# q, k, v, attention and wo as one pipeline: wide units between the attention steps

**Profiler page.** How to read it: one execution, slowest core, us unless ns; L and a number is a source line. 1 busy time by engine, 2 the same in 40 slices (tenths; PEclk the granted TensorE clock), 3 DMA queues, 4 the chain that set the end, 5 groups by cost and what they waited for, 6 DMA issues and landing times.

```text
span 1774.3 us, 16590 instructions; the slowest of 8 cores (1757.0 to 1774.3 us)
## 1 busy us (share of the span) xinstructions
PE 1324.4 (75%) x5968; PEld 558.1 (31%) x5968; DVE 909.2 (51%) x921; ACT 500.7 (28%) x592; POOL 147.8 (8%) x156
## 2 busy tenths in 40 slices
PE   2669999999999999898333599795777887774000
PEld 0224444444444444343222333231222222221000
DVE  5995666556665556510444313335455455444655
ACT  1123233232333323154111144343333333331000
POOL 1000000000000000000000000001322233321000
PEclk9889999999999999899555599896999999997555
DMA  5787676666666666940930046375455666541597
GB/s 198 285 301 254 234 252 226 238 235 240 243 230 245 230 246 239 236 73 14 167 58 0 1 142 214 136 232 131 89 137 130 142 143 135 120 124 71 199 261 249
DMA packets 74847, 314.98 MB, mean 178 GB/s; under 512 B 5264, under 2 KB 21696, under 8 KB 57360
## 3 DMA queue, kind: packets, MB, share of 16 engines
q1 hardware_dynamic: 27008, 192.98, 31.4%
q0 software_dynamic: 43280, 95.79, 23.3%
q10 hardware_dynamic: 4480, 25.17, 4.0%
HBM read 291.37 MB, written 56.10 MB: 196 GB/s over the span
## 4 chain that ended last, share of the span: by engine, by line
PE 68%; DVE 16%; DMA 9%; issue 3%; ACT 3%; POOL 0%; DVEq 0%; ACTq 0%; POOLq 0%; SPq 0%
PE PS L205 33%; PE PS L327 7%; PE PS L292 7%; PE PS L348 6%; PE PS L228 5%; DMA AR<-s_sc 4%; PE PS L338 2%; DVE AR L500 2%; DMA AR<-wq 2%; DMA AR<-xoe 2%; PE PS L278 2%; DVE AR L445 1%; DVE AR L517 1%; DVE AR L493 1%; DVE AR L437 1%
## 5 line engine op out<-in xcount | busy, mean ns | idle before, releaser
L205 PE MATMUL PS<-AR 128*128 128x512 bf16 x3072 | 679.4, 385 | 62.2 <-DVE AR L391 62.2
L205 PEld LDWEIGHTS PS<-AR 128*128 128x128 bf16 x3072 | 303.6, 99 | 437.6 <-issue 85.7
L529 ACT ACTIVATE AR<-AR 128x1024 bf16<-128x1024 f32 x96 | 101.5, 1057 | 481.6 <-PE PS L205 416.6
L390 DVE TENSOR_TENSOR AR<-AR 128x1024 bf16<-128x1024 f32 x96 | 117.6, 1225 | 223.4 <-PE PS L205 221.3
L607 ACT ACTIVATE AR<-PS 128x1024 bf16<-128x1024 f32 x128 | 130.9, 1024 | 238.0 <-PE PS L327 238.0
L327 PE MATMUL PS<-AR 128*128 128x512 bf16 x512 | 150.9, 423 | 33.0 <-DVE AR L493 23.8
L348 PE MATMUL PS<-AR 128*128 128x512 bf16 x512 | 113.1, 379 | 17.3 <-ACT AR L607 17.3
L292 PE MATMUL PS<-AR 128*128 128x512 bf16 x512 | 123.7, 386 | 2.6 <-DVE AR L465 1.7
L386 DVE TENSOR_TENSOR AR<-AR 128x1024 f32<-128x1024 f32 x96 | 117.5, 1224 | 9.9 <-DMA AR<-conv_w 1.7
L465 DVE SCALAR_TENSOR_TENSOR AR<-PS,c_projb,AR 128x512 f32<-128x512 f32 x64 | 48.0, 751 | 135.7 <-PE PS L292 98.2
L391 DVE TENSOR_TENSOR AR<-AR 128x1024 bf16<-128x1024 f32 x96 | 116.9, 1218 | 0.0
(11 more groups left out here) (103 smaller groups left out, 979.9 us busy)
## 6 DMA issues: line engine op xcount, KB each, us to landing
AR<-conv_w SPq DMA_DIRECT2D x96, 1536.0 KB, 7.3
AR<-xoe SPq DMA_DIRECT2D x16, 1026.0 KB, 7.5
AR<-xres ACTq DMA_DIRECT2D x16, 1024.0 KB, 6.0
y_sc<-AR SPq DMA_DIRECT2D x32, 512.0 KB, 4.0
AR<-s_sc POOLq DMA_DIRECT2D x16, 1024.0 KB, 10.7
AR<-proj_w POOLq DMA_DIRECT2D x1, 8192.0 KB, 65.5
AR<-up POOLq DMA_DIRECT2D x16, 512.0 KB, 8.6
AR<-down POOLq DMA_DIRECT2D x16, 512.0 KB, 11.2
```

The costliest lines, as they stand in the source:

```text
L205: mm = t.matmul(bank(j), ub[:, gs % 2, k, c, m * 128:(m + 1) * 128], xh[:, 4 * g + k, c, :], start=(g == 0 and k == 0), stop=(g == NG - 1 ...
L390: v.tensor_add(ub[:, gs % 2, :, 1, :], sg, wst[:, b, :, 1, :])
L529: s.activation(ub[:, gs % 2, :, 0, :], wst[:, b, :, 0, :], AF.Copy)
```

**Old kernel.**

| what | before |
|---|---|
| median of 3 runs | 1778.46 us |
| the profiled execution, its time | 1775.86 us |
| its span (slowest core) | 1774.3 us |
| spans of the 8 cores | 1757.0 to 1774.3 us |
| PE busy | 1324.4 us (75%) |
| DVE busy | 909.2 us (51%) |
| ACT busy | 500.7 us (28%) |

**Task.**

```python
x = conv(inputs, conv_w) + conv_b                       # 3 taps, 4096 -> 3 * 1024
q, k, v = split(x, 3)                                   # in blocks of 128 positions
qh, kh, vh = q @ wq + bq, k @ wk + bk, v @ wv + bv      # 16 heads of 64
scores = where(causal, einsum('bqhe,bkhe->bhqk', qh / 8, kh), -1e9)
o = einsum('bhqk,bkhe->bqhe', softmax(scores), vh)
o = (einsum('bqhe,hed->bqd', o, wo) + bo) @ proj_w + proj_b
x = layernorm(inputs + o)
x = layernorm(x + unpermute(gelu(permute(x) @ up) @ down))   # per head of 256 channels
```

**Change tried.** The 48 groups of q, k and v and the 16 of `wo` become one list of 64 units. Nine run first; then each of 17 steps runs a unit, the scores of slot i, a unit, the transposes of slot i-1, a unit, and the product with v of slot i-1 (steps 14 and 16, counted from 0, hold fewer units); the rest follow. The units use banks 6 and 7, and ACT evicts them in the same order. The slots now go through both position halves and both head groups so that a slot needs only units that have run. Scores contract over 64 rows, without the zero-filled copies. Maxima are per head; each head has its own exponential, which also sums its row; one multiplication normalises all heads. The bias of v is added when the output is evicted (four evictions, one per pair of heads), and the product of `bv` with `wo` goes. `wo` is loaded right after the convolution, `proj_w` in four parts while the pipeline runs.

```diff
+UNITS = []
+for tt in range(2):
+    for hg in range(2):
+        UNITS += [("q", hg * 4 + a, tt) for a in range(4)]
+        UNITS += [("k", hg * 4 + a, tt) for a in range(4)]
+        UNITS += [("v", tt * 4 + b, hg) for b in range(4)]
+for tt in range(2):
+    UNITS += [("o", m, tt) for m in range(8)]
+UNIT = {u: i for i, u in enumerate(UNITS)}
+NU = len(UNITS)
+LEAD = 9
+FILL = [(1, 1, 1)] * 13 + [(1, 1, 1), (1, 1, 0), (1, 1, 1), (0, 0, 0)]
...
-    khL = bf(AR, 28672, 8, 1024)
-    khH = bf(AR, 32768, 8, 1024)
-    vh_bf = bf(AR, 36864, 8, 1024)
-    o_bf = bf(AR, 40960, 8, 1024)
-    wo_bf = bf(AR, 16384, 8, 1024)
-    ao_bf = bf(AR, 20480, 8, 1024)
-    pw_bf = bf(AR, 0, 8, 4096)
+    kh_bf = bf(AR, 28672, 8, 1024)
+    vh_bf = bf(AR, 32768, 8, 1024)
+    o_bf = bf(AR, 36864, 8, 1024)
+    wo_bf = bf(AR, 40960, 8, 1024)
+    ao_bf = bf(AR, 45056, 8, 1024)
+    pw_bf = [bf(AR, 0, 8, 1024), bf(AR, 12288, 8, 1024), bf(AR, 4096, 8, 1024), bf(AR, 16384, 8, 1024)]
...
-    p_bf = bf(AR, 49152, 8, 128)
-    pT4 = bf(AR, 49664, 2, 8, 128)
-    pT2 = bf(AR, 49664, 2, 1024)
-    nmx = f32(AR, 50688, 8)
-    ssum8 = f32(AR, 50696, 8)
-    rec8 = f32(AR, 50704, 8)
+    p_bf = bf(AR, 49152, 2, 8, 128)
+    pT = bf(AR, 50176, 2, 8, 128)
+    nmx = f32(AR, 51200, 2, 8)
+    ssum = f32(AR, 51216, 2, 8)
+    rec = f32(AR, 51232, 2, 8)
+    tpbank = PS[:, 4, :].bitcast(BF16)
     psflat = PS[:, :, :].rearrange("p b n -> p (b n)")
-    ptbank = [PS[:, 4, :].bitcast(BF16), PS[:, 7, :].bitcast(BF16)]
...
-        for i in range(48):
-            bk, a, bb = i % 2, (i % 16) // 2, i % 2
-            if i == 0:
-                t.wait_ge(cv_rl, 16)
-                t.wait_ge(ev_dv, 6 * NP)
+        t.wait_ge(cv_rl, 16)
+        t.wait_ge(ev_dv, 6 * NP)
+        def unit(u):
+            kind, a, x = UNITS[u]
+            if u == UNIT["q", 0, 0]:
                 t.wait_ge(wq_ld, 16)
-            if i == 16:
+            if u == UNIT["k", 0, 0]:
                 t.wait_ge(wk_ld, 16)
-            if i == 32:
+            if u == UNIT["v", 0, 0]:
                 t.wait_ge(wv_ld, 16)
-            if i >= 2:
-                t.wait_ge(qkv_ev, i - 1)
+            if u == UNIT["o", 0, 0]:
+                t.wait_ge(wo_ld, 16)
+            if kind == "o":
+                t.wait_ge(o_ev, 8 * x + 8)
+            if u >= 2:
+                t.wait_ge(un_ac, u - 1)
+            fs, ts = slice(a * 128, (a + 1) * 128), slice(x * 512, (x + 1) * 512)
             for k in range(8):
-                if i < 16:
-                    l, r = wq_bf[:, k, a * 128:(a + 1) * 128], qkv_bf[:, k, bb * 512:(bb + 1) * 512]
-                elif i < 32:
-                    l, r = wk_bf[:, k, a * 128:(a + 1) * 128], qkv_bf[:, 8 + k, bb * 512:(bb + 1) * 512]
+                if kind == "q":
+                    l, r = wq_bf[:, k, fs], qkv_bf[:, k, ts]
+                elif kind == "k":
+                    l, r = wk_bf[:, k, fs], qkv_bf[:, 8 + k, ts]
+                elif kind == "v":
+                    l, r = qkv_bf[:, 16 + k, fs], wv_bf[:, k, ts]
                 else:
...
+                    l, r = wo_bf[:, k, fs], o_bf[:, k, ts]
+                mm = t.matmul(bank(6 + u % 2), l, r, start=(k == 0), stop=(k == 7))
+            mm.then_inc(un_mm, 1)
+        u = 0
+        while u < LEAD:
+            unit(u)
+            u += 1
+        for i in range(17):
+            for _ in range(FILL[i][0]):
+                unit(u)
+                u += 1
+            if i < 16:
+                tt, hg, b = i // 8, (i // 4) % 2, (i // 8) * 4 + i % 4
+                bs = slice(b * 128, (b + 1) * 128)
+                t.wait_ge(un_ac, UNIT["k", hg * 4 + 3, tt] + 1)
+                if i >= 2:
+                    t.wait_ge(exp_ac, i - 1)
+                for par in range(2):
+                    t.matmul(bank(2 * (i % 2) + par), c_ident[:, :], c_mask[:, :], start=True, stop=False)
+                for j in range(4):
+                    for par in range(2):
+                        rows64 = slice(64 * par, 64 * par + 64)
+                        mm = t.matmul(PS[:, 2 * (i % 2) + par, j * 128:(j + 1) * 128],
+                                      qh_bf[rows64, hg * 4 + j, bs], kh_bf[rows64, hg * 4 + j, bs],
+                                      start=False, stop=(j == 3), tile_position=(64 * par, 0))
+                mm.then_inc(sc_mm, 1)
+            for _ in range(FILL[i][1]):
+                unit(u)
+                u += 1
+            if i >= 1:
+                t.wait_ge(p_dv, i)
+                if i >= 2:
+                    t.wait_ge(pt_dv, i - 1)
+                for s in range(8):
+                    mm = t.transpose(tpbank[:, s * 128:(s + 1) * 128], p_bf[:, (i - 1) % 2, s, :], c_ident[:, :])
+                mm.then_inc(tp_mm, 1)
+            for _ in range(FILL[i][2]):
+                unit(u)
+                u += 1
+            if i >= 1:
+                tt, hg, b = (i - 1) // 8, ((i - 1) // 4) % 2, ((i - 1) // 8) * 4 + (i - 1) % 4
+                t.wait_ge(pt_dv, i)
+                t.wait_ge(un_ac, UNIT["v", b, hg] + 1)
+                if i >= 2:
+                    t.wait_ge(o_ev, i - 1)
+                for j in range(4):
+                    for par in range(2):
+                        h = hg * 8 + 2 * j + par
+                        mm = t.matmul(PS[64 * par:64 * par + 64, 5, j * 128:(j + 1) * 128],
+                                      vh_bf[:, b, h * 64:(h + 1) * 64], pT[:, (i - 1) % 2, 4 * par + j, :],
+                                      start=True, stop=True, tile_position=(0, 64 * par))
+                mm.then_inc(o_mm, 1)
+        while u < NU:
+            unit(u)
+            u += 1
...
+                    if tt == 0 and n % 8 == 0:
+                        t.wait_ge(pw_ld[n // 8], 16)
...
...
+        for i in range(17):
+            if i < 16:
+                v.wait_ge(sc_mm, i + 1)
+                v.reduce_max(nmx[:, i % 2, :],
+                             PS[:, 2 * (i % 2):2 * (i % 2) + 2, :].rearrange("p b (j n) -> p (b j) n", j=4),
+                             axis=AX.X, negate=True).then_inc(max_dv, 1)
+            if i >= 1:
+                v.wait_ge(tp_mm, i)
+                if i >= 3:
+                    v.wait_ge(o_mm, i - 2)
+                v.tensor_copy(pT[:, (i - 1) % 2, :, :].rearrange("p s n -> p (s n)"), tpbank).then_inc(pt_dv, 1)
+            if i < 16:
+                v.wait_ge(exp_ac, i + 1)
+                v.reciprocal(rec[:, i % 2, :], ssum[:, i % 2, :]).then_inc(rec_dv, 1)
+                v.wait_ge(rec_dv, i + 1)
+                v.tensor_mul(p_bf[:, i % 2, :, :], p_bf[:, i % 2, :, :],
+                             rec[:, i % 2, :].unsqueeze(2).to_broadcast([128, 8, 128])).then_inc(p_dv, 1)
...
-        for i in range(48):
-            a, bb = (i % 16) // 2, i % 2
-            sl = slice(bb * 512, (bb + 1) * 512)
-            s.wait_ge(qkv_mm, i + 1)
-            if i == 0:
-                s.wait_ge(bias_set, 1)
+        s.wait_ge(bias_set, 1)
+        def unit(u):
+            kind, a, x = UNITS[u]
+            s.wait_ge(un_mm, u + 1)
+            src, ts = bank(6 + u % 2), slice(x * 512, (x + 1) * 512)
+            if kind == "q":
+                ev = s.activation(qh_bf[:, a, ts], src, AF.Identity, bias=c_bqs[:, a:a + 1], scale=0.125)
+            elif kind == "k":
+                ev = s.activation(kh_bf[:, a, ts], src, AF.Identity, bias=c_bk[:, a:a + 1])
+            elif kind == "v":
+                ev = s.activation(vh_bf[:, a, ts], src, AF.Identity)
+            else:
+                ev = s.activation(ao_bf[:, a, ts], src, AF.Identity, bias=c_bo[:, a:a + 1])
+            ev.then_inc(un_ac, 1)
+        u = 0
+        while u < LEAD:
+            unit(u)
+            u += 1
+        for i in range(17):
+            for _ in range(FILL[i][0]):
+                unit(u)
+                u += 1
             if i < 16:
...
+                v_ = i % 2
+                s.wait_ge(max_dv, i + 1)
+                if i >= 2:
+                    s.wait_ge(tp_mm, i - 1)
+                for n in range(8):
+                    ex = s.activation(p_bf[:, v_, n, :], PS[:, 2 * v_ + n // 4, (n % 4) * 128:(n % 4 + 1) * 128],
+                                      AF.Exp, bias=nmx[:, v_, n:n + 1], accum_out=ssum[:, v_, n:n + 1])
+                ex.then_inc(exp_ac, 1)
+            for n in range(FILL[i][1] + FILL[i][2]):
+                unit(u)
+                u += 1
+            if i >= 1:
+                hg, b = ((i - 1) // 4) % 2, ((i - 1) // 8) * 4 + (i - 1) % 4
+                s.wait_ge(o_mm, i)
+                for j in range(4):
+                    c = hg * 4 + j
+                    o = s.activation(o_bf[:, c, b * 128:(b + 1) * 128], PS[:, 5, j * 128:(j + 1) * 128],
+                                     AF.Identity, bias=c_bv[:, c:c + 1])
+                o.then_inc(o_ev, 1)
+        while u < NU:
+            unit(u)
+            u += 1
...
-                s.wait_ge(wo_mm, 16)
```

(113 more changed lines are left out.)

**Forecast.** A ring through ACT's exponentials and a unit's eviction bounds each slot at 8.5 us; leading units 15.5, weight waits 6, slots 136, tail 7, last units 14 make 178 us against 286, 108 less: 1671 us, range 1645 to 1703.

**Effect.** Change in run time: -6.3%.

The changed kernel takes 1666.53 us (median of 4 runs) against 1777.03 us (median of 4); the ratio is 0.9365, 95% interval [0.9334, 0.9397], 110.5 us less. The profiled execution took 1660.31 us, its slowest core 1658.8 us. A few executions of a kernel run some per cent longer at a lower granted clock: medians count them, ratios do not, so a ratio is not the quotient of two medians.

The account below looks back on a forecast made before the run.

Parts of the forecast that it names:

- the sum: From the first q, k, v unit to the end of wo: leading units, weight waits, slots, tail and last units total 178 us.
- those gaps: PE's idle time in the 16 attention slots, 10.57 us each, where PE works a third of the time at half clock.
- The ring: Per attention slot: exponentials 2.9, eviction 0.7, unit 1.7, mask and scores 0.9, maximum 1.2, hand-offs 0.7: 8.1 us, 8.5 with summing.
- PE's own work: Per slot at full clock: three units 5.2 us, mask 0.4, 24 small matmuls about 1.5; 7.1 us.
- The clock: PE's granted clock during the slots: it should hold, as later slices with PE seven to eight tenths busy keep 0.9.
- The strongest way to a slower kernel: The ring's gaps keep PE at half clock: units 3.4 us, slot 16.5, stretch 320, kernel about 1812 us; slower given 0.025.
- The nine leading units with their weight waits: Before the slots: nine units of q, k and v 15.5 us, plus about 6 us waiting for weights wanted earlier.
- The slots and their tail: The attention part: 16 slots 136 us, plus the last slot's tail 7 us.
- The last eight units: After the slots: the eight last wo units, 14 us.
- the stretch before: Old kernel: q, k, v units 83 us, slots 169, bias product some 6, wo units 28; about 286 us.
- plain evictions of 128 columns: On ACT: about 0.26 us fixed per operation, so eight exponentials of 128 columns 2.9 us, four output evictions 1.5 us.
- the row sums: Summing inside the exponentials on ACT: something extra per slot, taking the ring from 8.1 to 8.5 us.

**Why the prediction was right, and where its reasons were not.**

The prediction was 1671 us (1645 to 1703); the kernel takes 1666.5 us, 110.5 less than before. The forecast of what sets a slot was right; what the gain was laid to was not the main part of it, and the sum came out partly by luck. Point by point:

- **The main cause is the order of the slots (look-ahead), and the hiding of matmuls comes second.** The prediction said that the change "puts units into those gaps" (a unit is a group of eight wide matmuls) and gave that the whole gain. The change also lets the transposes and the product of a slot follow the next slot's scores, so that three engines work on neighbouring slots (this is the look-ahead). With the new softmax but neither units between the steps nor look-ahead the time was 1784.7 us and a slot took 10.66 us. With look-ahead alone it was 1711.6 us (slot 5.83), with units alone 1749.9, with both 1666.5. So look-ahead wins 73.2 us without units and 83.4 with them; the units win 34.8 without look-ahead and 45.0 with it. This ranking holds for the places that the units have here: with look-ahead and one eviction moved the units win 60.4 us (1711.6 to 1651.2), and without look-ahead, where no other place was tried, three units in the slot's one long wait might win some 46 us more (an estimate from the slots of 10.66 and 13.56 us). The ring of the prediction, the closed chain of steps from one slot to the next, left out multiplication, transposes and product, and so had look-ahead in it, but did not name it as what pays.
- **The ring was right.** The slot was to be set by the exponentials, the eviction of a unit behind them on ACT, the unit that waits for that bank, scores and a maximum: 8.1 us and 0.4 for the summing. The trace shows this chain with 7.75 us. Moving only that eviction ahead of the exponentials took PE's wait of 0.76 us away, the slot to 6.94 us and the ratio to before from 0.9365 to 0.9289; with one exponential of 1.12 us in place of eight that take 2.75 the slot was 6.94 us too.
- **PE's own work** was put at 7.1 us per slot; where PE no longer waits, it is 6.94 us.
- **The clock held**, at 0.98 in the first 20 us of the slots and 1.00 after that. The strongest way to a slower kernel, PE falling to half clock in its waits, was a real danger: without look-ahead PE waited 4.4 us in every slot, a unit behind that wait took 3.62 us instead of 1.90, and that kernel kept a gain of only 1.4%.
- **The sum was right by terms that cancel.** The nine leading units with their weight waits took 28.6 us (751.00 to 779.58), not 21.5: units at half clock at first and after each wait, and 7.2 us of waiting for `wk` and `wv`. The slots and their tail took 128.0 us (to 907.60), not 143: the slots came every 7.66 us and not 8.5, since the eight exponentials with their sums took 2.75 us instead of 2.9 and 0.4, and the rest of the ring 0.2 less. The last eight units took 16.5 us, not 14. Together 173.1 us, not 178; the stretch before was 289.4 us, not 286. Within the exponentials two sizes cancel as well: plain evictions of 128 columns start 0.25 us apart where 0.36 was forecast, and the row sums, put at 0.05 us each, bring it to 0.34.
- **The new softmax is a cost in this pipeline.** With the old one the kernel takes 1646.8 us, ratio 0.9258 against 0.9365. The cost is in the ring: with the one eviction moved, the new softmax takes 1651.2 us, ratio 0.9289, and the two intervals overlap.

The kernel with neither part is 0.6% slower than before, some 10 us, and its trace shows most of that ahead of the slots: from the first unit to the first slot it takes 97.1 us (749.05 to 846.12) against 86.3 (750.04 to 836.36), 7.7 us of it in waits for `wk` and `wv`, which the new order of the units wants earlier. The slots come every 10.66 us against 10.58, so softmax, 64-row scores and the order of the slots together change the bare slot by less than 0.1 us.

What stays open: whether these three cancel each other; what all three units in the wait of a slot would win without look-ahead; and at the first projections PE waits 4.2 us (1.7 before) for residual rows, since ACT issues their load behind its last evictions (923.19 us). No run moved any of them.

**What to carry to other kernels.**

Where a stage is a chain over three engines, try first to let each engine work on the neighbouring slot: here that took the bare slot from 10.66 to 5.83 us. Other work between the steps pays beside it, and pays more after it (45.0 us against 34.8), since here a fill that didn't cover the wait left TensorE at half clock. Write the ring of a slot down by the program order of each engine: an eviction that stands behind long work on an in-order engine holds the bank, and moving that one took 0.8 us off every slot. Many small activations cost more than one large one (2.75 us against 1.12 here), and that shows in the time where ACT is on the ring. Before a sum is trusted for having come out, check its terms one by one.

**What the runs showed that was not expected.**

- Reading a row sum out of the activation (217 ns in the trace) is largely overlapped, and still not free: exponentials of 128 columns with their sums start 0.34 us apart, four plain evictions of 128 columns 0.25 us apart (857.50, 857.75, 858.00 and 858.25). That is 0.09 us each, about 0.7 us of the 2.75; no run had the eight exponentials without their sums.
- A fill of three units in a slot without look-ahead made the slot 2.90 us longer (10.66 to 13.56); 1.7 us of that is the unit behind the wait, which took 3.62 us instead of 1.90. With look-ahead the same three units made it 1.83 us longer (5.83 to 7.66).
